# A mixer of gated memory cells with a routed expert layer: the group norm spread over three steps of a body, and the output gate by tanh

### What is the reference?

```python
h = _layernorm(x) * (1 + ca) + sa                # outer norm, modulated
xn = _layernorm(h, ln_g, ln_b)                   # inner norm
x_t = xn @ W_up_l.T + b_up_l
r_t = xn @ W_up_r.T + b_up_r
x_c = silu(causal_conv(x_t))
i_pre = 15 * tanh((x_c @ W_i.T + b_i) / 15)
f_pre = 15 * tanh((x_c @ W_f.T + b_f) / 15)
o = sigmoid(x_t @ W_o.T + b_o)
# a step of the scan over tokens
m_t = maximum(ft + m, it); ie = exp(it - m_t); fe = exp(ft - m_t + m)
c = fe * c + ie * outer(vt, kt); n = fe * n + ie * kt
hs = (c @ qt) / maximum(sum(n * qt), 1)
# after it
hn = _layernorm(o * hs, mh_g, mh_b)              # by head
out = (hn + x_skip) * silu(r_t)
x = x + ga * (out @ W_down.T + b_down + h)
x = x + gb * routed_experts(_layernorm(x) * (1 + cb) + sb)
```

### Which lines change?

`layer_norm_in` and `rstd_a` run in step 0, `layer_norm_h`, `rstd_b` and `residual` in step 1, `layer_norm_out` stays in step 2. `gate_exponents` and `split_r` move from the end of step 1 to step 2, after `weigh`. The rows of the gate sums no longer lie in the buffer z but in num and hh. The sigmoid is computed from tanh, as tanh(x/2) + 1 with the factor 2 put into the epsilon, so that a step loads two function tables.

```diff
-LN_STEP = 2
+IN_STEP, MOD_STEP, OUT_STEP = 0, 1, 2
...
-        b_row, m_row = (z.rearrange("p (r u) d -> p r (u d)", r=2)[:, r, :] for r in range(2))
+        b_row, m_row = num.rearrange("p h e -> p (h e)")[:, 0:GT], hh
...
             def gate_branch(t, n, seg):
-                nc.scalar.preload_act_table(ACT.Silu)
                 act.wait_ge(out_ready, n + 1)
...
                         decay(g, odd, t, seg)
+                        if front and s == IN_STEP:
+                            rstd_a(b.g + 2)
                         if front and s == 0:
                             xn_halves(b.front, nxt, seg)
                     if t0:
+                        nc.scalar.preload_act_table(ACT.Silu)
                         if s > 0:
                             gate_branch(t, n, seg)
-                        nc.scalar.preload_act_table(ACT.Sigmoid)
...
-                        drained(nc.scalar.activation(sig_o[t % 2], src(seg, f"o{t}"), ACT.Sigmoid))
+                        drained(nc.scalar.activation(tanh_o[t % 2], src(seg, f"o{t}"), ACT.Tanh, scale=0.5))
...
-                    if front and s == LN_STEP:
-                        rstd_a(b.g + 2)
                     if t1:
                         head_squares(t1[2], t1[3])
-                    if front and s == LN_STEP:
+                    if front and s == MOD_STEP:
                         rstd_b(b.g + 2)
...
-                    if b.has_front and s == LN_STEP:
-                        residual(b.g + 2)
...
-                    if b.has_front and s == 1:
+                    if b.has_front and s == MOD_STEP:
+                        residual(b.g + 2)
+                    if b.has_front and s == OUT_STEP:
                         split_r(b.front, 1 - b.odd)
...
-            def layer_norm_h(g):
+            def layer_norm_h(g, seg=None):
...
-                dve.wait_ge(r_ready, g)
+                if seg:
+                    wait_filled(dve, seg, f"xT{KD - 1}")
...
-                link(nc.vector.tensor_tensor(by_head(hh), num[:, :, 0:HD], by_head(sig_o[t % 2]), ALU.mult))
-                nc.vector.scalar_tensor_tensor(den_eps, den, HD * EPS_IN, den, ALU.mult, ALU.mult)
+                link(nc.vector.scalar_tensor_tensor(by_head(hh), by_head(tanh_o[t % 2]), 1.0, num[:, :, 0:HD], ALU.add, ALU.mult))
+                nc.vector.scalar_tensor_tensor(den_eps, den, 4 * HD * EPS_IN, den, ALU.mult, ALU.mult)
...
+                    if front and s == IN_STEP:
+                        layer_norm_in(b.g + 2)
                     if t0:
                         weigh(b.odd, s, seg)
+                    if front and s == MOD_STEP:
+                        layer_norm_h(b.g + 2, seg)
+                    if front and s == OUT_STEP:
+                        gate_exponents(b.front)
                     if t2:
                         out_low(*t2[2:], seg)
                     if t3:
                         tok_low(*t3[2:], seg)
-                    if front and s == LN_STEP:
-                        layer_norm_in(b.g + 2)
                     if t1:
                         mix(*t1[1:], seg)
-                    if front and s == LN_STEP:
-                        layer_norm_h(b.g + 2)
...
-                    if front and s == LN_STEP:
+                    if front and s == OUT_STEP:
                         layer_norm_out(b.g + 2)
...
                     if front and s == 1:
                         gate_sums(b.front, seg)
-                        gate_exponents(b.front)
```

More of the change, by code:

```diff
@@ L244, in adaln_kernel @@
         v_ext = [take(H * HV).rearrange("p (h e) -> p h e", h=H) for _ in range(2)]
-        sig_o = [take(HID) for _ in range(2)]
+        tanh_o = [take(HID) for _ in range(2)]
         silu_r = [take(HID) for _ in range(2)]
@@ L1386, in split_r @@
             def split_r(g, odd):
-                r, left = m_row[0:H, :], f_row[0:H, :]
+                r = left = f_row[0:H, :]
                 mid = i_row[0:H, 0:GT // 2].bitcast(F16)
@@ L1401, in split_r @@
                 nc.gpsimd.tensor_copy(r16[odd][32:32 + H, :], mid).then_inc(r_ready, 1)
+                pool.wait_ge(r_ready, g + 1)
             def body(b):
@@ L1594, in gate_exponents @@
             def gate_exponents(g):
-                ir, br, mr = i_row[0:H, :], b_row[0:H, :], m_row[0:H, :]
+                ir, br, mr, rr = i_row[0:H, :], b_row[0:H, :], m_row[0:H, :], f_row[0:H, :]
                 row_a, row_g, row_w = (rows[q:q + H, :] for q in (ROW_A, ROW_G, ROW_W))
                 nc.vector.tensor_tensor(row_a, ir, br, ALU.subtract)
-                link(nc.vector.tensor_tensor(mr, br, mr, ALU.subtract))
-                link(nc.vector.tensor_copy(r_end, tiles(mr)[:, :, P - 1]))
-                nc.vector.tensor_tensor(tiles(row_g), tiles(mr), per_head(m_prev[:, 0:TPG], P), ALU.add)
+                link(nc.vector.tensor_tensor(rr, br, mr, ALU.subtract))
+                link(nc.vector.tensor_copy(r_end, tiles(rr)[:, :, P - 1]))
+                nc.vector.tensor_tensor(tiles(row_g), tiles(rr), per_head(m_prev[:, 0:TPG], P), ALU.add)
                 nc.vector.tensor_tensor(tiles(row_w), tiles(row_a), per_head(r_end, P), ALU.add)
```

### What did one profiled run look like?

How to read it: one execution, slowest core, us unless ns; L and a number is a source line. 1 busy time by engine, 2 the same in 40 slices (tenths; PEclk the granted TensorE clock), 3 DMA queues, 4 the chain that set the end, 5 groups by cost and what they waited for, 6 DMA issues and landing times.

```text
span 1323.2 us, 25734 instructions
## 1 busy us (share of the span) xinstructions
PE 1132.9 (86%) x7574; PEld 688.5 (52%) x7575; DVE 976.8 (74%) x2383; ACT 595.5 (45%) x1243; POOL 519.7 (39%) x499
## 2 busy tenths in 40 slices
PE   6649999899899979988988988997449898998994
PEld 2225555555556546555555655665325455555552
DVE  6374895986886796797687688797667776676677
ACT  2416557446635727634744662564232233333321
POOL 0524243233342342243323325122069934444446
PEclk9779999899989979988988997998569999999997
DMA  9101010010111002001001010223334312222235
GB/s 365 38 0 41 1 33 30 22 49 18 33 34 34 21 13 66 18 17 50 21 31 49 18 33 2 66 69 93 116 115 131 107 36 42 46 47 42 45 93 174
DMA packets 62496, 74.79 MB, mean 57 GB/s; under 512 B 11189, under 2 KB 54845, under 8 KB 61637
## 3 DMA queue, kind: packets, MB, share of 16 engines
q1 hardware_dynamic: 55220, 63.64, 14.9%
q0 software_dynamic: 6144, 8.92, 4.1%
q10 hardware_dynamic: 1040, 1.05, 0.3%
HBM read 47.37 MB, written 26.49 MB: 56 GB/s over the span
## 4 chain that ended last, share of the span: by engine, by line
PE 36%; issue 23%; DVE 23%; POOL 7%; ACT 6%; DVEq 2%; DMA 2%; SPq 1%; POOLq 0%; ACTq 0%
PE bank L516 12%; PE bank L1024 7%; PE bank L1034 4%; PE bank L897 3%; PE bank L1058 3%; DVE arena L1559 2%; PE bank L880 2%; ACT arena L1179 1%; PE bank L858 1%; POOL arena L1463 1%; DVE arena L1660 1%; POOL arena L1379 1%; DVE arena L1655 1%; POOL arena L1384 1%; PE bank L753 1%
## 5 line engine op out<-in xcount | busy, mean ns | idle before, releaser
L516 PE MATMUL bank<-arena 128*128 128x512 f16 (+3 forms) x2592 | 536.8, 362 | 26.6 <-DVE arena L1854 16.6
L516 PEld LDWEIGHTS bank<-arena 128*128 128x128 f16 (+1 forms) x2592 | 249.5, 102 | 283.7 <-issue 26.8
L1024 PE MATMUL bank<-arena 128*128 x720 | 174.5, 386 | 20.1 <-issue 19.5
L1416 POOL TENSOR_TENSOR arena<-arena 128x512 f32<-128x512 f32 x31 | 40.0, 1292 | 281.7 <-DVE arena L1660 281.7
L1952 DVE SCALAR_TENSOR_TENSOR arena<-bank,gate_w,arena 128x256 f32 x240 | 104.6, 477 | 26.9 <-issue 25.5
L1024 PEld LDWEIGHTS bank<-arena 128*128 x720 | 68.5, 99 | 90.8 <-issue 28.7
L1034 PE MATMUL bank<-arena 128*128 x720 | 88.6, 273 | 0.6 <-DVE arena L1992 0.5
L1034 PEld LDWEIGHTS bank<-arena 128*128 128x128 f16 x720 | 70.1, 98 | 23.1 <-issue 3.1
L897 PE MATMUL bank<-arena 128*128 128x65 f32 x512 | 77.4, 314 | 0.0
L1347 ACT ACTIVATE arena<-bank 128x512 f32<-128x512 f32 x60 | 35.8, 597 | 89.0 <-PE bank L1024 89.0
L1351 ACT CAST arena<-arena 128x512 f16<-128x512 f32 x60 | 37.1, 618 | 85.2 <-DVE arena L1987 85.2
(11 more groups left out here) (268 smaller groups left out, 2216.1 us busy)
## 6 DMA issues: line engine op xcount, KB each, us to landing
arena<-in_ew SPq DMA_DIRECT2D x32, 384.0 KB, 3.1
arena<-in_x SPq DMA_DIRECT2D x10, 512.0 KB, 4.6
res_dram<-arena SPq DMA_DIRECT2D x9, 512.0 KB, 3.2
arena<-res_dram SPq DMA_DIRECT2D x32, 128.0 KB, 2.1
tok_dram<-arena SPq DMA_DIRECT2D x32, 128.0 KB, 1.9
tok_rows<-arena SPq DMA_DIRECT2D x32, 128.0 KB, 1.8
x_res<-arena SPq DMA_DIRECT2D x32, 128.0 KB, 1.8
arena<-x_res SPq DMA_DIRECT2D x8, 512.0 KB, 4.8
```

Of the source, the lines that this page charges most:

```text
L516: mm = eng.matmul(o, xa if w_moving else wa, wa if w_moving else xa, start=start and n == 1, stop=stop and n == last)
L1024: mm = pe.matmul(o, row_of(w[wi][:, :, at:at + EI]), tok_groups[:, bass.ds(g, 1), xi, k, :, :].rearrange("p g b n -> p (g b) n"), start=(n ...
L1416: nc.gpsimd.tensor_tensor(o, o, mh_g, ALU.mult).then_inc(out_chain, 1)
```

### What were the times without the change?

| what | value |
|---|---|
| median of three runs | 1321.19 us (1314.29 to 1324.99) |
| the profiled execution | 1325.25 us, its span 1323.2 us |
| mean granted TensorE clock | 0.919 |
| busy: TensorE, VectorE, ScalarE, GpSimd | 86%, 74%, 45%, 39% |
| step 0 of one body, 412 to 442 us: TensorE busy, VectorE busy, clock | 29.75 us, 17.13 us, 1.00 |
| step 1, 442 to 468 us | 21.37 us, 22.89 us, 0.97 |
| step 2, 468 to 499 us | 27.21 us, 27.73 us, 0.78 |
| step 3, 499 to 520 us | 20.70 us, 15.81 us, 0.96 |
| a load of a function table on ScalarE | 1.283 us |

### What was predicted before the run?

VectorE was taken to set the pace in steps 1 and 2: 0.5 us longer and 3.9 us shorter, some 3.4 us a body, perhaps 1 us more from the clock. 4 x 6.5 = 26 us gave 1296 us, range 1268 to 1320.

### What happened to the run time?

The kernel now needs 1.1% more time.

The changed kernel takes 1330.84 us (median of 6 runs, 1328.76 to 1336.97); the kernel before, run beside it, 1317.74 us (6 runs, 1314.18 to 1324.99). The ratio is 1.0106, with a 95% interval of 1.0070 to 1.0142: the changed kernel is slower by about 1%.

A forecast was written before the change was run, and what follows sets the result against it.

The forecast's parts named there:

- strongest other way: Residual on GpSimd slows the gate sums, step 1's output projection waits behind layer_norm_h; 2.5 us a body net loss, 1337 us.
- the 26 us that were forecast for them: Gain over six to seven loop bodies, 4 x 6.5 us, from moving norm work out of steps 1 and 2.
- Step 1 becomes 0.5 us longer: VectorE, step 1: layer_norm_h adds 5.4 us, fills a 1.6 us wait, and gate_exponents takes 3.3 us away.
- Step 2 becomes 3.9 us shorter: VectorE, step 2: 5.4 and 1.8 us leave, gate_exponents adds 3.3 us; about 3.9 us shorter.
- The second wait of TensorE vanishes: End of step 2: TensorE's 3 us wait behind ScalarE's skip-branch copy mostly vanishes, with perhaps 1 us more from low clock.
- The dropped table load: nothing: One table load less frees ScalarE, which is rarely the last to come; counted as no gain.
- the first wait of TensorE: Start of step 2: TensorE idles about 5 us until weigh has drained a bank; said to stay, with its low clock.

### Why was the prediction wrong?

The forecast was 1296 us (1268 to 1320 us), with a chance of 0.70 for faster; the kernel is slower by 1.06% (1.0070 to 1.0142), at 1330.84 us beside 1317.74 us. For slower by over 1% the forecast gave 0.09. Its strongest other way named two mechanisms that came true: `residual`, the sum on GpSimd that belongs to the moved norm, runs beside the gate sums on VectorE, and the down projection on TensorE waits behind the inner part of the norm. It did not name the late load of the first body.

**The main cause of the slower kernel: the first body of the loop, which the forecast never looked at, took 99.7 us instead of 86.4 us.** These 13.3 us are as much as the medians differ (13.1 us). Two pieces make them up, each shown by undoing it alone:
- The statistics of x, put at the head of step 0, asked for a load that had been issued 5 us earlier. VectorE waited 5.07 us, ScalarE's reciprocal root of the variances stood ahead of the split of the next group's input, and TensorE stood still for 5.05 us and then ran 24 matmuls in 8.00 us instead of 5.36 us. With the statistics behind the weighing of the scores and the reciprocal root behind the exp table, this stretch went from 23.56 back to 16.30 us and the kernel to a ratio of 1.0042 to the kernel before.
- The gate exponents, put ahead of the low half of the output in step 2, held up the down projection: TensorE waited 4.66 us, and then 12 matmuls took 2.72 us at a granted clock of 0.50. The GpSimd sum ran beside the exponents here and had stretched their first subtraction from 0.67 to 2.83 us. With the low halves first, the stretch went from 33.17 to 25.96 us and the kernel to a ratio of 1.0057.

**The second cause: the other bodies did not give the 26 us that were forecast for them.** The forecast was 4 us a body, for six to seven bodies. The six steady bodies together took 641.6 us instead of 649.4 us in the traces, 1.3 us each. Even that may be no gain: the traced execution of before was 7.5 us slower than its median, and if that lay in these bodies, they took about 642 us in a median one (an estimate). TensorE's idle time in them fell by 5 us, from 55.4 to 50.3 us. The next steps say why.

**"Step 1 becomes 0.5 us longer" failed.** It was 4.4 us longer (26.04 to 30.46 us). Moving the norm's arithmetic was counted rightly, but the GpSimd sum moved with it, beside the gate sums, and the forecast named this collision only as the other way and put it at nothing in its own sum. One scan took 3.17 instead of 1.27 us and one tiny copy 2.12 instead of 0.16 us, 3.86 us together. With the GpSimd sum ahead of the gate branch both went back to their old durations and the kernel to 1322.66 us, a ratio of 1.0009, although other operations of VectorE were stretched in their place.

**"Step 2 becomes 3.9 us shorter": the sign was right, the size was not, and the reasons were others.** It was 5.4 us shorter. The stretching by the GpSimd sum left this step: two operations had taken 1.06 and 2.33 us there, and take 0.17 and 0.49 us now. But VectorE, which was to set the pace, then stood still for 4.11 us at the end of the step, waiting for TensorE's scores; over the bodies such waits grew from 4.0 to 26.2 us. Time taken from VectorE was no longer time taken from the step.

**"The second wait of TensorE vanishes" was right, but a new one came.** The wait behind ScalarE's copy of the skip branch, 19.2 us, went to nothing; a wait of 22.8 us for the low half of the output came, 18 us of it in step 1 of the steady bodies, where the inner part of the norm now stands ahead of it. The forecast saw this order too, and again only as the other way. With the low halves first it vanished, and TensorE's wait for the weighing of the scores grew by 24.1 us.

**"The dropped table load: nothing" was wrong for the kernel before, and the runs show no gain from it in the changed one.** With the gate by tanh alone the kernel before took 1312.08 us, a ratio of 0.9933; VectorE's wait of 1.59 us for ScalarE in step 1 fell to 0.17 us. With the norm spread and the sigmoid kept, the ratio was 1.0085 (1.0056 to 1.0113), not higher than with both. So it seems that the two halves of the change aim at the same 1.6 us of VectorE, and the second to come finds it filled.

Two small readings: the first wait of TensorE, taken as 5 us a body, is 3.9 us on average (30.8 us in eight waits, 5.0 us the longest), and 26 us less than 1321 us is 1295 us. Neither bears on the outcome.

With all three orders altered at once (the statistics later, the GpSimd sum earlier, the low halves first) the kernel took 1316.96 us, a ratio of 0.9948. Of the 13.3 us of the first body 3.6 us did not come back. They go with the earlier GpSimd sum: in step 2 of the first body two waits of TensorE of 0.43 and 1.37 us were followed by 6.5 us at a granted clock of 0.50, and the stretch took 30.67 us; with the low halves first and the sum left where it was, it took 25.96 us.

### What carries over to other kernels?

When work is moved to an earlier step, look at the first pass of the loop by itself: its inputs may have been issued only just before, and a stretch in which TensorE has no gap has nothing to win and all to lose. Move the work of the partner engine in your forecast as well, and price what it will now run beside. And keep what releases TensorE (here the low half of the output) ahead of any inserted work. In step 1 of the steady bodies here, where VectorE set the pace, this only moved the wait; in step 2 of the first body, where TensorE did, it gave back 7.2 us.

### What did the runs show of the hardware?

In these traces wide GpSimd operations stretched some VectorE operations and left others alone. Stretched were a scan of 8x512 (1.27 to 3.17 us), a copy of 8x4 (0.16 to 2.12 us), a multiplication of two SBUF operands of 128x260 (0.42 to 2.07 us) and a tensor_scalar of 128x8 (0.17 to 1.07 us), while the addition with one operand in PSUM right behind took its usual 0.43 us. The size of the VectorE operation did not protect it: the smallest, the copy, lost most in proportion and ended when the GpSimd operation did.

The Trainium skill, page "SBUF — State Buffer", section "Who interferes with whom", states that a VectorE instruction with two SBUF inputs contends with a GpSimd instruction that reads SBUF, that a copy or tensor_scalar in a two-port mode contends with GpSimd too, and that whoever issues first keeps the shared ports for the whole instruction while the other blocks fully. By that rule, the trace agrees: the scan, whose two inputs lie in SBUF, ends 1.1 us after the GpSimd operation beside which it began, and the 8x4 copy ends within 0.02 us of one.

TensorE's clock: after the wait of 5.05 us the same 24 matmuls took 8.00 us, and 5.36 us where TensorE had waited only 0.43 us. The granted clock was 0.50 (1.2 GHz) for the first 5.2 us of them, and 0.86 in the mean of that stretch, against 1.00 before the change. A single wait of 5 us thus cost about 7.3 us. Shorter waits were followed by the lower level too: two of 0.43 and 1.37 us by 6.5 us at a clock of 0.50, in step 2 of the first body with all three orders altered.
